# TensorE multiplies the identity with itself in six places of a four-layer graph network

**Profiler page.** The page is one execution under the profiler, slowest core; times in us unless marked ns, Lnnn a source line. Parts: engine busy times, 40 slices in busy tenths (PEclk is TensorE's granted clock), DMA queues, the critical chain, the costliest instruction groups (busy, mean ns, idle before and its releaser), DMA issues.

```text
span 841.0 us, 12214 instructions
## 1 busy us (share of the span) xinstructions
PE 760.5 (90%) x3726; PEld 586.4 (70%) x3726; DVE 643.2 (76%) x1664; ACT 580.5 (69%) x1209; POOL 241.6 (29%) x737
## 2 busy tenths in 40 slices
PE   5999998989999999999569999989996948999986
PEld 4788887767889999878446666656773326777774
DVE  4888776797887877777879999876884746878773
ACT  4555554897777677566389999975774827777772
POOL 5654430000000000010456555255760024232310
PEclk9999999999999999999769999999997978999999
DMA  7600000000000000000000000001000000101111
GB/s 218 158 1 1 1 1 1 0 1 1 0 1 1 1 1 1 1 0 1 0 1 1 2 1 1 1 2 51 0 2 0 1 0 1 39 26 35 30 33 43
DMA packets 21466, 13.90 MB, mean 17 GB/s; under 512 B 749, under 2 KB 19866, under 8 KB 21402
## 3 DMA queue, kind: packets, MB, share of 16 engines
q1 hardware_dynamic: 21402, 13.13, 5.5%
HBM read 8.94 MB, written 4.19 MB: 16 GB/s over the span
## 4 chain that ended last, share of the span: by engine, by line
PE 67%; DVE 13%; ACT 11%; issue 6%; POOL 1%; DMA 1%; SPq 0%; DVEq 0%; ACTq 0%; POOLq 0%
PE bank L297 11%; PE bank L299 11%; PE bank L298 11%; PE bank L692 11%; ACT scratch_f L897 5%; PE bank L518 4%; PE bank L774 4%; PE bank L660 3%; PE bank L664 3%; PE bank L710 3%; PE bank L661 3%; DVE scratch_f L1262 2%; PE bank L698 2%; PE bank L734 2%; DVE scratch_f L1311 1%
## 5 line engine op out<-in xcount | busy, mean ns | idle before, releaser
L897 ACT ACTIVATE scratch_f<-bank,lstm_bias 128x512 f32<-128x512 f32 (+1 forms) x252 | 145.1, 638 | 22.5 <-PE bank L664 15.5
L488 POOL TENSOR_TENSOR scratch_f<-col_hi,col_lo 128x512 f32<-128x512 f32 x16 | 34.9, 2184 | 322.6 <-DVE col_lo L1278 252.0
L290 ACT ACTIVATE scratch_f<-x_stream,ln_bias,ln_rstd 128x128 f32<-128x128 f32 x256 | 104.7, 483 | 27.0 <-POOL ln_bias L282 26.9
L692 PE MATMUL bank<-scratch_f 128*128 128x512 f32 (+3 forms) x256 | 95.8, 517 | 4.2 <-DVE scratch_f L1311 4.2
L297 PE MATMUL bank<-col_hi,scratch_r 128*128 128x512 f32 (+1 forms) x252 | 93.4, 370 | 4.3 <-ACT scratch_f L897 3.2
L298 PE MATMUL bank<-col_lo,scratch_r 128*128 128x512 f32 (+1 forms) x252 | 92.9, 369 | 0.0
L299 PE MATMUL bank<-col_hi,scratch_r 128*128 128x512 f32 (+1 forms) x252 | 92.8, 368 | 0.0
L297 PE MATMUL bank<-adjT_hi,scratch_r 128*128 128x512 f32 x192 | 79.1, 412 | 3.3 <-DVE col_lo L1219 2.1
L948 ACT ACTIVATE scratch_f<-scratch_f,soft_bias 128x512 f32<-128x512 f32 (+3 forms) x128 | 80.6, 633 | 0.0
L518 PE MATMUL bank<-ident,scratch_f 128*128 128x128 f32 x304 | 52.2, 301 | 29.9 <-ACT scratch_f L1057 15.9
L692 PEld LDWEIGHTS bank<-scratch_f 128*128 128x128 f32 x256 | 46.3, 190 | 43.8 <-issue 37.0
(11 more groups left out here) (192 smaller groups left out, 1907.7 us busy)
## 6 DMA issues: line engine op xcount, KB each, us to landing
x_stream<-in_x SPq DMA_DIRECT2D x16, 256.0 KB, 5.0
out_x<-x_stream SPq DMA_DIRECT2D x16, 256.0 KB, 2.3
adj_rows<-in_adj SPq DMA_DIRECT2D x2, 1024.0 KB, 6.3
scratch_f<-in_L_gnn_Whh SPq DMA_DIRECT2D x1, 768.0 KB, 11.0
scratch_f<-in_L_gnn_W SPq DMA_DIRECT2D x2, 128.0 KB, 2.4
scratch_f<-in_L_gnn_Wqkv SPq DMA_DIRECT2D x1, 192.0 KB, 2.8
scratch_f<-in_L_gnn_Wg SPq DMA_DIRECT2D x2, 64.0 KB, 6.0
gat_w<-in_L_gnn_W SPq DMA_DIRECT2D x1, 64.0 KB, 1.7
```

The costliest lines, as they stand in the source:

```text
L290: i = act.activation(N[:, st.ring(lag, ring), c, :], X[:, bass.ds(b, 1), c, :].rearrange("p o d -> p (o d)"), ACT.Relu, bias=nbias[:, r, c ...
L692: mm = pe.matmul(bank[7][:, t0:T], N[:, r, c, :], PT[:, c, t0:T], start=(c == 0), stop=(c == CH - 1))
L897: i = act.activation(tile_view(TG[:, k, g, :], p), tile_view(bank[4 * k + g], p), ACT.Tanh, bias=lstm_bias[:, p - 1, g:g + 1], scale=1.0 i ...
```

**Timings so far.**

- time, median of 3: 842.2 us (841.0 to 842.97)
- the profiled execution, its own time: 842.76 us
- span of its profile: 841.0 us
- TensorE matmuls busy: 760.5 us, 90% of the span
- VectorE busy: 643.2 us, 76%
- ScalarE busy: 580.5 us, 69%
- GpSimd busy: 241.6 us, 29%
- TensorE's share of the chain that ended last: 67%

**Task.**

```python
h = jnp.maximum(_layernorm(x), 0.0); x = x + L0(h, adj, ...)  # graph convolutions, then LSTMs over windows of 1 to 4 nodes
h = jnp.maximum(_layernorm(x), 0.0); x = x + L1(h, adj, ...)  # graph attention
h = jnp.maximum(_layernorm(x), 0.0); x = x + L2(h, adj, ...)  # two linear layers, each with a batch norm
h = jnp.maximum(_layernorm(x), 0.0); x = x + L3(h, adj, ...)  # causal attention

# L1: e = leaky_relu(s1[:, :, None] + s2[:, None, :]), masked by adj; softmax(e) @ (h @ W)
# L2: agg = A_hat @ h; z = relu(batchnorm(agg @ W1.T + b1)); batchnorm(z @ W2.T + b2)
#     batchnorm takes its mean and variance over all samples and nodes
# L3: softmax(causal(q @ k.T * scale + adj)) @ v @ Wo
```

**Change tried.** A helper issues `n` matmuls of the identity with itself into a given bank. They wait on nothing and signal nothing, and what they write is overwritten before anything reads it. They are called in six places: three in the graph attention (13 ahead of the preparation of A-hat, 8 behind it, 9 in the first step that has a sample in phase 1 with number 1), 22 behind the last `l2_step`, 12 behind the last `l2b_step`, and 12 in the second step of the causal attention.

```diff
+            def keep_busy(n, bk):
+
+                for i in range(n):
+                    pe.matmul(bank[bk][:, i % CH * P:(i % CH + 1) * P], ident[:, :], ident[:, :], start=True, stop=True)
+
...
                 if st.has(1):
                     b, r = st.b(1), st.ring(1, 2)
+                    if b == 1:
+                        keep_busy(9, 3)
                     pe.wait_ge(gat["nt"], b + 1)
...
             def gat_between(j):
                 if j == 0:
+                    keep_busy(13, 3)
                     prepare(A_HAT)
+                    keep_busy(8, 3)
...
             pipeline(pe, 6, 2, 4, l2_step, first=7)
+            keep_busy(22, 7)
...
                 if st.has(0):
                     back_to_rows(st, att)
+                    if st.b(0) == 1:
+                        keep_busy(12, 5)
...
+            keep_busy(12, 5)
             pe.wait_ge(att["w_split"], 1)
             pe.wait_ge(l2_kept, NB)
             pipeline(pe, 8, 4, 4, att_step)
```

**Outcome.** About level: a run takes 0.32% less time than it did.

| | before | after |
|---|---|---|
| time, median | 842.2 us (840.95 to 844.86, 14 runs) | 839.74 us (837.43 to 841.23, 14 runs) |
| ratio | | 0.9968, 95% interval 0.9956 to 0.9979 |
| span of the profile | 841.0 us | 838.4 us |
| TensorE busy | 760.5 us, x3726 | 772.9 us, x3878 |
| VectorE, ScalarE busy | 643.2, 580.5 us | 643.2, 580.4 us |

By the ratio the change is a gain of 2.7 us (842.2 times 0.0032), with an interval of 1.8 to 3.7 us; the two medians differ by 2.5 us. TensorE is busy 12.4 us more: 76 identity products, each listed as two instructions, make the 152 more. The other engines do the same work in the same time.

A forecast was written before the change was run, and what follows sets the result against it. The prediction took TensorE at half clock to limit the second linear layer and VectorE to limit the graph attention from 410 to 425 us; 1.7 + 2 + 1.5 = 5.2 us took 842.2 to 837.0 us, range 833.5 to 841.0.

The forecast's parts named there:

- Second linear layer, counted as 1.7 us: Behind 22 fillers, its first eight instructions could win 2.4 us at full clock; 1.7 counted, as the clock may briefly fall.
- Causal attention, counted as 1.5 us: First samples' chained transposes and products, 682 to 699 us: 3.3 us at full clock, 1.5 counted because small pieces risk it.
- Graph attention, counted as 2 us: Pipeline fill: about three projection-like pieces and transposes, 4 us at full clock; 2 counted, as VectorE limits 410 to 425 us.
- the way to the slow side: Clock falls despite fillers; eight behind A-hat take 3.7 us, delaying first real transposes over 1 us; time 844.5 us, slower 0.06.
- The sum: Three places, second linear layer, graph attention and causal attention: 1.7 + 2 + 1.5 = 5.2 us, from 842.2 to 837.0 us.
- Slower by half-rate fillers at the causal attention: Twelve fillers at half clock take 5.5 us in a 4.78 us hole; part of the slower case ending at 844.5 us.

**Why the prediction came out as it did.**

The main cause of the measured 2.7 us is that TensorE's real work behind the two barriers of the two-layer stage, and at the start of the causal attention, runs at 2.4 GHz for longer. With the 46 identity products of these three places alone the kernel took 0.9970 (0.9957 to 0.9983) of the time before; with all 76 it took 0.9968 (0.9956 to 0.9979). With 33 identity products in the first barrier's hole and none elsewhere the stage behind it took 28.86 us instead of 31.33, and the kernel 0.9978 (0.9965 to 0.9991). The forecast was 837.0 us, in a range of 833.5 to 841.0, and the time was 839.74. The direction held, and so did the mechanism in two of the three places; the forecast gain of 5.2 us was about twice the measured one. Below, the fill of an attention is the stretch from its first back-transposes to its first attention product. Point by point:

- **Second linear layer, counted as 1.7 us.** The forecast held that TensorE limits this stage, that the full clock would be worth 2.4 us, and that the clock might still fall for a short time in the idle rest of the hole. All of that held. The stage takes 31.33 us without identity products, 30.56 in the trace of the change, and 28.86 or 28.87 in two traces with 33 of them, which fill the hole, so the full clock is worth 2.5 us. With 22 of them 2.5 us stay idle. In two traces of three the clock fell in spite of them, at about 646 us in the trace of the change, after the stage's work had begun, and 0.8 us were earned; in the third it held and all 2.5 us were. The term lies between.
- **Causal attention, counted as 1.5 us.** Its fill became 1.0 us shorter in all three traces that have the change's 12 and 12 identity products (27.20 to 27.26 us against 28.25 before). The term was too large by half a microsecond: in the trace of the change the clock fell again among the small matmuls between waits, to a mean of 0.54 in 690 to 695 us.
- **Graph attention, counted as 2 us.** This is the step that failed. The forecast was that the 30 identity products there (13 ahead of the preparation of A-hat, 8 behind it, 9 ahead of the second sample's projection) would earn half of some 4 us that the full clock was worth. With them alone the kernel took 1.0005 (0.9989 to 1.0022) of the time before, and leaving them out of the change cost nothing that can be measured. It was not that the clock had no price there. Without any the fill took 34.6 to 35.2 us in five traces; with all 30 it took 32.05, 33.42 and 34.60. The traces split it at the second sample's projection. Up to there the 13 and the 8 won nothing: it began 22.80 to 23.12 us into the fill in the five traces without them and 22.94 to 24.46 in the four with them. The forecast had named VectorE as the limit there, and before the change this projection did wait 3.78 us for VectorE. From the projection on the nine paid: 9.11 to 10.30 us with them, 11.62 to 12.08 in all six traces without. What the forecast named as the way to the slow side happens in part of the executions: the clock falls during the A-hat transposes, the 8 identity products behind them take 2.81 instead of 1.95 us, and they hold up the second sample's back-transposes, which began 10.87 us into the fill in one trace and 9.23 in that of the change. With only the 13 and the 8 the fill was 35.73 us, longer than in any trace without. So the term lumped together a part that earned nothing and could lose (0.5 us in the trace with the 13 and the 8 alone, 1.3 us in one with the nine on top), and a part that earned 1.8 to 3.0 us in three traces. The nine alone were not run. Why the median of twelve executions with the 30 alone shows no gain at all is not shown: there are four traces, and the one of these twelve executions that was traced had the highest mean granted clock of them, 0.980, where ten had 0.974 to 0.976.
- **The sum.** The forecast added three terms. The parts measured alone come to less than the whole: 1.0005 for the graph attention's identity products, 0.9994 for the barrier's 22 and 0.9992 for the causal attention's 24 make 0.9991, against 0.9968 for all. That is 1.9 us, and the four intervals together leave it uncertain by about 2.2 us, so it may be noise. The traces suggest one real reason as well. A barrier filled alone may move the causal attention to where it meets another clock: its fill was 30.02 us with the 22 alone and 28.86 us with 33 alone, against 28.24 and 28.25 in three traces without either, while with its own identity products it was 26.63 to 27.26 us in four traces.
- **Slower by half-rate fillers at the causal attention (5.5 us of them in a hole of 4.78).** In the trace with the 46 identity products the second twelve did run at 1.2 GHz and took 4.90 us. They ended just as the transposes behind them became possible, and nothing was lost.

Two kernels that are the same program up to the first barrier's hole left the same 2.51 us of it idle, and one kept the clock while the other lost it: 28.87 against 30.57 us for the same stage. So the outcome is not set by the program alone. The Trainium skill, page "TensorE: Matmul & The Clock Gate", section "What's actually happening", says of the gate's measuring that it runs freely and "doesn't reset when your kernel starts". By that rule the same hole can keep the clock in one execution and lose it in the next, and these two traces agree with it.

**What to carry to other kernels.**

Work that only keeps TensorE's clock up pays where a hole in front of a long TensorE-limited stage can be filled to its end: here 33 identity products for a hole of 7.4 us, with 2.5 us won in the stage in both traces, while with 22 it was 0.8 us in two traces and 2.5 in one. In a pipeline's fill, where the next real work stands right behind the filler in the same queue, count the filler at the low clock as well as at the high one; if it then reaches past the moment at which that work becomes possible, it can cost what it wins, and where another engine sets the time there it wins nothing (the 13 and the 8 here). Judge such a change by the lengths of its stretches in several traces and by many timed runs, as two traced spans can differ by 2.6 us for reasons ahead of the change.

**What was not expected of the hardware.**

- The clock can fall after work has come back: in the trace of the change TensorE was idle for 2.52 us, began again at 645.14, and went to 1.2 GHz at about 646.0, where it stayed until about 649.4 us while it was busy all the time. With the 46 identity products alone it began again at 646.91 and fell at about 648.2.
- An idle time of 2.1 us had uneven results too. After the 13 identity products of the graph attention TensorE waited 2.1 us in four traces; in two the clock stayed at 2.4 GHz through the A-hat transposes, and in two it fell in the middle of them.
- The first back-transposes of the graph attention, ahead of all changed places, began at 402.9 to 405.5 us in nine traces, a spread as large as the whole gain.
